# Euclidean attention head: every second high part of the turned probabilities moves from ScalarE to VectorE

## The diff under test

In the Euclidean head alone, ScalarE makes the high parts of the odd units; for the even units VectorE makes the high part with a copy, waits for its own copy, and then makes the low part. The waits for the turned unit and for the free buffer move with the copy.

```diff
@@ -588,6 +588,10 @@
         p_ready = a.sem("p_ready")
         t_ready = a.sem("t_ready")
         high_ready = a.sem("high_ready")
+
+        if l2:
+            high_here = a.sem("high_here")
+        BY_SCALAR = [c for c in range(UNITS) if not l2 or c % 2]
         low_ready = a.sem("low_ready")
         pv_done = a.sem("pv_done")
         o_turned = a.sem("o_turned")
@@ -856,7 +860,15 @@
 
                 def make_low(c):
                     k, r = old
-                    dve.wait_ge(high_ready, UNITS * (R * k + r) + c + 1)
+                    g = R * k + r
+                    if c in BY_SCALAR:
+                        dve.wait_ge(high_ready, len(BY_SCALAR) * g + BY_SCALAR.index(c) + 1)
+                    else:
+                        n = (UNITS - len(BY_SCALAR)) * g + c // 2 + 1
+                        dve.wait_ge(t_ready, (R + g) * UNITS + c + 1)
+                        dve.wait_ge(pv_done, UNITS * g + c + 1)
+                        dve.tensor_copy(t_sb[:, c % TB, 0, :], t_ps[:, c % 2, :]).then_inc(high_here, 1)
+                        dve.wait_ge(high_here, n)
                     dve.tensor_tensor(t_sb[:, c % TB, 1, :], t_ps[:, c % 2, :], t_sb.bitcast(F32)[:, c % TB, 0, :],
                                       ALU.subtract).then_inc(low_ready, 1)
 
@@ -936,7 +948,7 @@
                             act.activation(root[:, r, t:t + 1], shift[:, r, t:t + 1], ACT.Sqrt,
                                            bias=qn_sb[:, r, t, 0:1]).then_inc(r_ready, 1)
                 for c in range(UNITS):
-                    if old:
+                    if old and c in BY_SCALAR:
                         make_high(c)
                     if mid and l2:
                         if c < PIECES:
```

## The program it belongs to

```python
def _l2(q, k, v):
    d = jnp.sqrt(jnp.sum(jnp.square(q[:, :, None, :] - k[:, None, :, :]), axis=-1))
    return jnp.einsum('bnm,bme->bne', jax.nn.softmax(-d, axis=-1), v)
...
q = jnp.einsum('bnd,hde->bhne', x, Wq) + bq[None, :, None, :]
k = jnp.einsum('bnd,hde->bhne', x, Wk) + bk[None, :, None, :]
v = jnp.einsum('bnd,hde->bhne', x, Wv) + bv[None, :, None, :]
outs = [fn(q[:, h], k[:, h], v[:, h]) for h, fn in enumerate(_HEAD_FNS)]
```

## The kernel as it stood

| what | value |
|---|---|
| time, median of 3 runs | 15916.22 us (15910.93 to 15925.46) |
| the profiled execution's own time | 15913.02 us |
| its span | 15911.5 us |
| TensorE matmul busy in the span | 14899.1 us (94%) |
| VectorE busy | 13151.1 us (83%) |
| ScalarE busy | 12658.3 us (80%) |
| granted TensorE clock, mean | 0.97 of full speed |

### One profiled run, no edit

One profiled execution on the slowest core, in us unless ns is written; L12 is line 12 of the kernel. 1 busy time (PEld: TensorE's weight loads), 2 busy tenths in 40 slices (PEclk: granted clock), 3 DMA queues, 4 the chain that ended last, 5 costly groups with the idle time before them and its releaser, 6 DMA issues. The chain is left out here.

```text
span 15911.5 us, 319053 instructions
## 1 busy us (share of the span) xinstructions
PE 14899.1 (94%) x114688; PEld 13658.4 (86%) x114688; DVE 13151.1 (83%) x17117; ACT 12658.3 (80%) x14868; POOL 523.2 (3%) x740
## 2 busy tenths in 40 slices
PE   8998789999999999999999999999999988898599
PEld 6877489999999999999999999999888877777366
DVE  3444689999999999999999999999888879766444
ACT  3322389999999999999999999999877778898222
POOL 0000300000000000000000000000000000000200
PEclk9999799999999999999999999999999999999699
DMA  2001422122212212212213213212100025100300
GB/s 93 15 33 38 136 81 88 62 75 91 75 60 94 95 37 96 96 34 99 94 33 102 91 33 104 88 40 98 49 24 24 24 105 209 64 24 8 106 28 27
DMA packets 738582, 1102.62 MB, mean 69 GB/s; under 512 B 90272, under 2 KB 615776, under 8 KB 729648
## 3 DMA queue, kind: packets, MB, share of 16 engines
q1 hardware_dynamic: 627120, 693.05, 13.2%
q0 software_dynamic: 111104, 405.00, 7.6%
HBM read 709.48 MB, written 388.43 MB: 69 GB/s over the span
## 5 line engine op out<-in xcount | busy, mean ns | idle before, releaser
L1446 ACT ACTIVATE distances_diff<-distances_q,distances_ks 128x1024 f32<-128x1024 f32 x8704 | 9099.6, 1141 | 215.9 <-PE distances_d_ps L1407 142.1
L1407 PE MATMUL distances_d_ps<-ident,distances_diff 128*128 128x128 f32 x69632 | 8001.6, 274 | 75.6 <-issue 41.4
L1407 PEld LDWEIGHTS distances_d_ps<-ident,distances_diff 128*128 128x128 f32 x69632 | 7668.3, 142 | 245.3 <-ACT distances_diff L1446 169.5
L1499 DVE SCALAR_TENSOR_TENSOR distances_acc<-distances_q,distances_ks,distances_acc 128x1024 f32<-128x1024 f32 x6144 | 7476.0, 1280 | 0.0
L1407 PE MATMUL distances_d_ps<-ident,distances_larger 128*128 128x128 f32 x8192 | 1076.4, 275 | 89.7 <-DVE distances_larger L1490 89.4
L1407 PEld LDWEIGHTS distances_d_ps<-ident,distances_larger 128*128 128x128 f32 x8192 | 936.8, 142 | 97.4 <-DVE distances_larger L1490 97.4
L860 DVE TENSOR_TENSOR l_t<-l_t_ps,l_t 128x512 fp32r<-128x512 f32 x1024 | 690.8, 687 | 370.9 <-ACT l_t L913 367.5
L386 PE MATMUL attend_o_ps<-attend_v,attend_t 128*128 128x256 f32 x4096 | 957.4, 379 | 0.0
L913 ACT CAST products_t<-products_t_ps 128x512 fp32r<-128x512 f32 x1024 | 595.9, 583 | 441.1 <-PE products_t_ps L762 369.1
L1490 DVE TENSOR_SCALAR distances_larger<-distances_q,distances_ks 128x1024 f32<-128x1024 f32 x1024 | 774.2, 756 | 200.4 <-DMA distances_q<-rows 200.2
L860 DVE TENSOR_TENSOR products_t<-products_t_ps,products_t 128x512 fp32r<-128x512 f32 x1024 | 699.5, 689 | 281.2 <-ACT products_t L913 273.4
(11 more groups left out here) (184 smaller groups left out, 14118.9 us busy)
## 6 DMA issues: line engine op xcount, KB each, us to landing
distances_q<-rows POOLq DMA_DIRECT2D x64, 4096.0 KB, 25.9
dist<-distances_d SPq DMA_DIRECT2D x256, 1024.0 KB, 4.6
distances_d<-dist SPq DMA_DIRECT2D x128, 1024.0 KB, 5.3
l_s<-dist SPq DMA_DIRECT2D x32, 4096.0 KB, 12.2
parts<-project_sT POOLq DMA_DIRECT2D x64, 576.0 KB, 4.4
distances_ks<-ks SPq DMA_DIRECT2D x256, 132.0 KB, 2.2
v<-project_v POOLq DMA_DIRECT2D x64, 256.0 KB, 2.8
products_k<-parts SPq DMA_DIRECT2D x32, 512.0 KB, 4.2
```

Source lines behind the costliest of these rows:

```text
L1407: mm = pe.matmul(d_ps[:, par, j, t * P:(t + 1) * P], src[:, t * P:(t + 1) * P], ident[:, :], is_transpose=True, start=start and t * P % BA ...
L1446: act.activation(diff[:, (par * n_abs + n) % TURN, :], q_sb[:, e, :], ACT.Abs, bias=ks_sb[:, par, j, minus_k:minus_k + 1], scale=0.5).then ...
L1499: dve.scalar_tensor_tensor(sums, q, k2, sums, ALU.max, ALU.add).then_inc(acc_done, 1)
```

## Measured

The kernel needs nearly the same time, 0.18% more.

The changed kernel takes 15946.08 us (median of 18 runs, 15935.98 to 15959.66) against 15917.51 us for the kernel before in runs beside it (18 runs, 15908.59 to 15930.74): ratio 1.0018, 95% interval 1.0011 to 1.0025. It is slower by 28.6 us. The interval's upper part lies beyond 0.2%, its middle just inside.

The account below looks back on a forecast made before the run. ScalarE bounds before, a loop through VectorE after: a pair's loop goes from 25.6 to 29.3 us and half of 5.2 us once-a-pair work stays, so 31.9 us, 1.1 more, times 32 about 35 us: 15950 us, range 15885 to 15990.

Parts of the forecast that it names:

- ScalarE set the pace before, with 191 of 200 us busy: Euclidean head before: ScalarE bounds, TensorE busy 186 and VectorE 139; the change takes 4.6 us a pair off ScalarE.
- the loop of four units grows from 6.40 to 7.32 us: Two-buffer loop, Euclidean head: the chain through VectorE lengthens it, so a pair's loop goes from 25.6 to 29.3 us.
- the work done once a pair is hidden by half, 2.6 of 5.2 us: Euclidean head, outside the loop: two table loads and the turn-over between pairs take 5.2 us; half stays.
- a pair goes up by 1.1 us, 35 us in all: Euclidean head: a pair goes from 30.8 to 31.9 us, times 32 pairs, giving 15950 us, 0.2% slower.
- the engines might run further apart and hide all, for 15868 us: Rival, Euclidean head: TensorE works ahead during copies, a pair takes 29.3 us, 48 us less; over 0.2% faster given 0.22.
- by busy time a pair would fit in some 28 us: Euclidean head after the change: counting busy time alone, all engines' work for a pair fits in some 28 us.

Follow-up runs that it names:

- the four other kernels: Changed kernel with scores ahead of the odd low part 0.9967, with odd units 0.9982; kernel before with scores ahead 1.0001, with a spare VectorE pass 0.9999.

## Afterwards

### Why the prediction was right

The main cause of the measured loss of 28.6 us (15917.51 to 15946.08 us) is a longer chain of waits in the Euclidean head, which works through 32 pairs of query tiles, and not the added work of VectorE. The copies put VectorE's odd low part, its taking of scores, the even copy and the even low part one behind the other, between ScalarE's odd high part and the next turning that TensorE waits for. The chain closes to a loop of four units: from the low part of an even unit through two turnings, two products and a piece of scores on TensorE (3.39 us) and the odd high part on ScalarE to these four steps on VectorE, the last of which is the low part four units on; in the trace it takes 7.35 to 7.46 us. It makes the usual pair (the most frequent step from one pair's start to the next) 0.77 us longer, 30.71 us instead of 29.94. That is some 23 of the 28.2 us that the head takes longer from its first pair's start to its last; the other 5 lie where TensorE stops at the turn of the program's loop, and are not shown to be the change's. With the taking of scores moved ahead of the odd low part, and every engine's work the same, the kernel took 0.9967 of the time before (0.9954 to 0.9979), where the change as made took 1.0018. With a pass of VectorE as long as the copy added to the kernel before at a place outside any loop, the ratio was 0.9999 (0.9989 to 1.0008).

- *That ScalarE set the pace before, with 191 of 200 us busy,* held, and its relief is real: 8 high parts of 0.58 us a pair left it. It did not decide, because the pace passed to the loop. The Trainium skill, Perfetto Trace Analysis, section Identifying the Most-Contended Engine, tells to optimize the engine of highest occupancy first. By this case's trace that alone is not enough: the fullest engine was relieved, ScalarE fell from 191 to 161 us of 200, and the time rose.
- *That the loop of four units grows from 6.40 to 7.32 us* held in the second number: in the kernel after, four units took 7.46 us from one even low part to the next but one (14105.83 to 14113.29), and 7.35 from the copy at 14109.35 to the one at 14116.70. The sum left out the small gaps between engines of 0.03 to 0.2 us, and counted each duration whole where the next instruction starts some 0.08 us before the former ends; the two nearly cancel. The first number is not shown to be a loop that held the kernel before: in its exponentials, ScalarE's high parts start 1.61 us apart (14117.71 and 14119.32, in the rows below) without idle time, 6.44 us for four, so ScalarE's own work gives the same pace as the summed loop. That ScalarE sat idle only 20.9 of 400 us ahead of its high parts, while VectorE waited 126.8 us for them, speaks for ScalarE's work.
- *That the work done once a pair is hidden by half, 2.6 of 5.2 us,* held in its sum, and by luck: 4 x 7.35 = 29.4 us of the mean pair of 31.79 are loop, which leaves 2.4. But the mean holds a stop of TensorE in every fourth pair (last section), which is no work done once a pair. Without it the usual pair went from 29.94 us, 4 x 6.44 = 25.8 of them at ScalarE's pace, to 30.71, 29.4 of them loop: the work done once a pair fell from 4.2 to 1.3 us, so more than half was hidden. The stops add 0.9 us a pair to the mean before and 1.1 after, and with them the forecast's 5.2 and 2.6 are met again. What was hidden is above all the table load for the exponential. Before, it stood fully in ScalarE's way, as the timeline of the kernel before shows:

```profile
14113.06 0.58 ACT L913 CAST l_t<-l_t_ps 128x512 fp32r<-128x512 f32 x1
14113.66 1.28 ACT L918 ACT_TABLE_LOAD   x1
14114.95 1.15 ACT L918 ACTIVATE l_s<-l_s,l_root 128x1024 f32<-128x1024 f32 x1
...
14116.10 0.57 ACT L913 CAST l_t<-l_t_ps 128x512 fp32r<-128x512 f32 x1
...
14117.71 0.57 ACT L913 CAST l_t<-l_t_ps 128x512 fp32r<-128x512 f32 x1
...
14119.32 0.58 ACT L913 CAST l_t<-l_t_ps 128x512 fp32r<-128x512 f32 x1
```

  The high parts around the load are 3.04 us apart, and the next two 1.61, so it cost 1.43 us. After the change, the high part at 14106.93, behind a load of 1.28 us at 14104.23, still waited 0.16 us for TensorE: that load cost nothing. The Trainium skill, ScalarE: Activation LUTs, section What ACT_TABLE_LOAD costs, gives 1283 ns for the load, as measured here, and 2.66 us with a drain for a whole switch; here the whole switch cost 1.43 us, and the measurement decides.
- *That a pair goes up by 1.1 us, 35 us in all,* was slightly high: the mean pair went up by 0.94 us and the usual pair by 0.77; from the head's first small root on ScalarE to its last it was 28.2 us. The forecast of 15950 us stood against 15946.08.
- *That the engines might run further apart and hide all, for 15868 us,* did not come about with this order. The remark that by busy time a pair would fit in some 28 us was right, all the same, and a gain of that size, 48 us, is there for the same work in another order. With the taking of scores ahead of the odd low part the kernel took 15886.03 us where the kernel before took 15935.43 on the same chip, 49 us less, with a usual pair of 28.3 us.

More than two buffers for the split unit were not tried. The high part would then no longer wait for the product two units back. By the rows of the kernel after, the odd high part at 14110.15 could start when its unit is turned, at 14109.63, so about 0.5 of the loop's 7.46 us would go (an estimate); the rest of the loop would stay.

### What to carry to other kernels

Whether it pays to move work from a full engine to one with idle time depends on the loop through the buffers that the new place lies in, and not on the idle time alone: write down the loop from a buffer's release to its next release, with one instruction of each engine in its order, and sum it before and after. The same move lost here with VectorE making the high parts of the even units (loop summed to 7.32 us, 1.0018 of the time before) and paid with the odd ones (6.74 us, 0.9982). Where an engine does several things in a row, those that nobody waits for soon (here the taking of scores) should not stand between a result that was waited for and the next result that somebody waits for. The same work in another order was here worth 0.5%, from 1.0018 to 0.9967, while equal work in no loop cost nothing.

### What the hardware showed that was not expected

At the turn of the program's loop, whose body holds four pairs, TensorE stands still for about 3 us with nothing in the profile that it waits for, and then runs at half its clock. The timeline of the kernel after, TensorE alone, then the row of the kernel before, and the windows view of TensorE in the kernel after (stretch, length, busy, granted clock, DMA):

```profile
14148.98 1.43 PE L781 MATMUL l_o_ps<-l_t,l_v 128*128 128x256 f32 x8 [0.71 <-DVE l_t L872]
14153.40 1.11 PE L766 MATMUL l_t_ps<-ident,l_s 128*128 128x128 f32 x4 [2.99 <-issue]
```

```profile
14131.16 1.11 PE L762 MATMUL l_t_ps<-ident,l_s 128*128 128x128 f32 x4 [3.11 <-issue]
```

```profile
14140.00:14150.00 10.00, 8.58 (x58) 1.00 0.07 16
...
14153.00:14157.00 4.00, 3.60 (x11) 0.50 0.02 6
14157.00:14161.00 4.00, 4.00 (x24) 0.79 0.00 0
14161.00:14170.00 9.00, 8.05 (x57) 1.00 0.39 128
```

The four turnings take 1.11 us there instead of 0.60, and the granted clock is 0.50 to 14157 us, the lower of its two levels (1.2 of 2.4 GHz); it is back at full by 14161. The kernel before has the same stop (3.11 us at its 14131.16). A pair's start is marked by its first small root on ScalarE. Between the starts of neighbouring pairs lie mostly 30.7 to 30.8 us in the kernel after, and 35.5 to 36.2 where a turn falls in, so each turn costs about 5 us in this head. In the kernel before, whose usual pair takes 29.94 us, a turn makes its pair 33.1 to 34.5 us in most cases and the pair ahead of it 31.0 to 31.5. Over 30 usual pairs the turns add some 27 us before and 32 after; in the traces of the four other kernels they add 24 to 36, so it is not shown that the change made them dearer. Why TensorE stands still at the turn was not tested.
